# Dilated attention written out step by step, its values stored and loaded in dilated order, its causal zeroing on Pool

**Profiler page.** How to read it: one execution, slowest core, us unless ns; L and a number is a source line. 1 busy time by engine, 2 the same in 40 slices (tenths; PEclk the granted TensorE clock), 3 DMA queues, 4 the chain that set the end, 5 groups by cost and what they waited for, 6 DMA issues and landing times. The chain is left out here.

```text
span 1796.4 us, 28703 instructions
## 1 busy us (share of the span) xinstructions
PE 1452.8 (81%) x9626; PEld 865.3 (48%) x9655; DVE 899.3 (50%) x2074; ACT 559.6 (31%) x1061; POOL 272.0 (15%) x236
## 2 busy tenths in 40 slices
PE   7597978689983079999964468998989959899997
PEld 4266656446553067878743341342434224444544
DVE  2455545133335545445457657675756043636353
ACT  2022322311123333333331320454545721212121
POOL 0000000000007723333046210000000010000000
PEclk9588989889995589999976675898989989999999
DMA  4914040020406735445133056123220040000000
GB/s 151 162 65 48 5 45 1 6 90 12 158 0 192 276 117 149 137 136 147 53 120 99 24 82 101 72 24 37 31 30 1 1 191 1 12 0 12 0 12 12
DMA packets 69648, 126.25 MB, mean 70 GB/s; under 512 B 8561, under 2 KB 52538, under 8 KB 68282
## 3 DMA queue, kind: packets, MB, share of 16 engines
q1 hardware_dynamic: 60730, 111.45, 24.9%
q0 software_dynamic: 3072, 8.39, 1.4%
q10 hardware_dynamic: 5760, 5.25, 0.8%
HBM read 86.72 MB, written 38.01 MB: 69 GB/s over the span
## 5 line engine op out<-in xcount | busy, mean ns | idle before, releaser
L2256 DVE CUSTOM_DVE_ANT_0 c_masked<-c_bank,c_masks 128x512 f32<-128x512 f32 x256 | 165.5, 689 | 74.6 <-PE c_bank L2132 74.0
L2232 ACT ACTIVATE c_probs<-c_score 128x512 f32<-128x512 f32 x256 | 145.6, 602 | 109.6 <-PE c_score L2161 102.7
L1395 PE MATMUL e_h<-e_xh,m_wh 128*128 128x128 f16 x640 | 129.1, 225 | 0.0
L1395 PE MATMUL e_h<-e_xl,m_wh 128*128 128x128 f16 x640 | 126.6, 221 | 0.0
L1395 PE MATMUL e_h<-e_xh,m_wl 128*128 128x128 f16 x640 | 126.4, 221 | 0.0
L2132 PE MATMUL c_bank<-c_ks,c_qs 65*128 65x512 f16 x256 | 113.0, 447 | 7.6 <-PEq L47 5.6
L2449 DVE CAST f_high<-f_hf 128x512 bf16<-128x512 f32 x96 | 44.4, 463 | 144.7 <-ACT f_hf L2430 143.6
L1447 ACT ACTIVATE e_hf<-e_h,e_b_in 128x128 f32<-128x128 f32 x320 | 91.3, 369 | 75.3 <-PE e_h L1395 75.2
L640 DVE TENSOR_REDUCE a_mx<-a_bank 128x4 f16<-128x512 f32 (+2 forms) x192 | 82.3, 466 | 60.3 <-PE a_bank L485 58.1
L2160 PE MATMUL c_score<-c_masks,ident 128*128 128x512 f16 x256 | 101.0, 395 | 10.6 <-DMA c_ks<-k_parts 9.9
L1406 PE MATMUL e_y<-m_wh,e_hh 128*128 x320 | 89.8, 280 | 19.7 <-issue 15.0
(11 more groups left out here) (368 smaller groups left out, 2976.7 us busy)
## 6 DMA issues: line engine op xcount, KB each, us to landing
g_raw<-in_moe_w SPq DMA_DIRECT2D x32, 512.0 KB, 4.8
e_raw<-in_ffn_w SPq DMA_DIRECT2D x32, 352.0 KB, 3.3
ffn_high<-e_raw_high SPq DMA_DIRECT2D x32, 176.0 KB, 1.9
ffn_low<-e_raw_low SPq DMA_DIRECT2D x32, 176.0 KB, 1.9
f_wl<-ffn_low SPq DMA_DIRECT2D x1, 5632.0 KB, 22.8
x_slots<-x_zeros SPq DMA_DIRECT2D x1, 5120.0 KB, 17.7
e_xt<-x_slots SPq DMA_DIRECT2D x40, 128.0 KB, 2.0
y_slots<-e_y ACTq DMA_DIRECT2D x40, 128.0 KB, 3.4
```

The lines of the kernel that those rows point to most:

```text
L1395: last = pe.matmul(hb[half * GROUPS + g][:, n * P:(n + 1) * P], weights(ws, base + (c * HID + hc * P), P), xs[:, half, c * P:(c + 1) * P], ...
L2232: act.activation(probs[:, n % 2, h, :], score[p % SCORE_BANKS][:, :], ACT.Exp).then_inc(exp_done.sem, 1)
L2256: dve.tensor_tensor_reduce(masked[:, u % 2, :], banks[u % MAX_BANKS][:, :], mask_q[:, t, :], 1.0, MASKED, ALU.add, ALU.max, mx[:, t, h:h + ...
```

**Timings so far.**

| what | value |
|---|---|
| median of 3 runs | 1797.91 us (1794.61 to 1812.21) |
| the profiled execution, its own time and span | 1799.26 us, span 1796.4 us |
| PE busy | 1452.8 us (81%), 9626 instructions |
| DVE (Vector) busy | 899.3 us (50%) |
| ACT (ScalarE) busy | 559.6 us (31%) |
| POOL busy | 272.0 us (15%), 236 instructions |
| DMA packets | 69648, 126.25 MB |
| projection of q and k | from 19.6 us |
| first maximum of the attention | 67.45 us |
| last copy of the attention's normalised output | 354.33 us, 0.59 us long |

**Reference program.**

```python
def _branch(q, k, v, w, r):
    n_seg, eff = (t // w, w // r)
    h = jnp.arange(h_)
    idx = (h % r)[:, None] + jnp.arange(eff)[None, :] * r
    pos = jnp.arange(n_seg)[None, :, None] * w + idx[:, None, :]
    ...
    scores = jnp.einsum('bhsid,bhsjd->bhsij', qg, kg)
    scores = jnp.where(causal, scores, jnp.finfo(scores.dtype).min)
    m = scores.max(-1, keepdims=True)
    p = jnp.exp(scores - m)
    s = p.sum(-1, keepdims=True)
    o = jnp.einsum('bhsij,bhsjd->bhsid', p, vg) / s
    lse = m[..., 0] + jnp.log(s[..., 0])
    ...
outs, lses = zip(*[_branch(q, k, v, w, r) for w, r in SEGMENTS])
m = L.max(0)
wts = jnp.exp(L - m)
y = (wts[..., None] * O).sum(0) / wts.sum(0)[..., None]
...
x = _layernorm(x + y @ o_w + o_b, axis=-1)
```

**Modification.** The value projection moves into the first stage (`first_projection`, written out instead of looped), which stores the values, widened with ones, to DRAM; `Values.load` brings one sequence's values back in the order of the three branches, with heads reordered so that each load reads whole runs. The attention is written out as one row of 4 x 28 steps of one unit; the work that ends a batch has steps of its own behind it, which are steps of the next batch too. The transposed scores have no causal matmul; Pool zeroes the later keys in the exponentials with a select. There are three score banks and six buffers of exponentials, and a unit is weighed four steps after its scores. `Settled`, which a later stage used already, replaces `Norm`. Cut to its core:

```diff
+HEAD_ORDER = (0, 2, 1, 3)
+def head_slot(h):
+    return 4 * HEAD_ORDER.index(h % 4) + h // 4
+class Values:
+    LOADS = 16 * 9
+    def __init__(self, ctx, nc, dram):
+        self.dram = dram
+        self.ve = [ctx.enter_context(nc.sbuf_tensor(f"a_ve{n}", [P, BLOCKS, H, 2 * DH], F32)) for n in range(2)]
+        self.stored = [ctx.semaphore(f"a_v_stored{n}") for n in range(B)]
+        self.loaded = [ctx.semaphore(f"a_v_loaded{n}") for n in range(B)]
+    def load(self, sp, i):
+        ve, done = self.ve[i % 2], self.loaded[i]
+        rows = self.dram[i * SEQ:(i + 1) * SEQ, :, :]
+        sp.wait_ge(self.stored[i], 16 * TILES)
+        sp.dma_start(ve[:, 0:TILES, :, :], rows.rearrange("(j p) h d -> p j h d", p=P)).then_inc(done, 16)
+        for j in (4, 5):
+            for odd in range(2):
+                heads = slice(8 * odd, 8 * odd + 8)
+                src = rows[(j - 4) * 256:(j - 3) * 256, heads, :].rearrange("(p two) h d -> two p h d", two=2)[odd]
+                sp.dma_start(ve[:, j, heads, :], src).then_inc(done, 16)
+        for q in range(4):
+            heads = slice(head_slot(q), head_slot(q) + 4)
+            src = rows[:, heads, :].rearrange("(p four) h d -> four p h d", four=4)[q]
+            sp.dma_start(ve[:, 6, heads, :], src).then_inc(done, 16)
...
+def first_projection(nc, k, wq, wk, wv, bias, bv, q_dram, k_dram, stacks, values):
+        @block.tensor
+        def _(pe):
+            for i in range(B):
+                cols = slice(i * SEQ, (i + 1) * SEQ)
+                for j in range(NM):
+                    w, m = (wq, j) if j < KD else (wk, j - KD)
+                    if i >= 1:
+                        pe.wait_ge(lo_ready.sem, lo_ready.at(i - 1, j + 1))
+                    for c in range(KD):
+                        last = pe.matmul(ps[j][:, :], w[:, c, m * P:(m + 1) * P], k["xT"][:, c, cols], start=(c == 0), stop=(c == KD - 1))
+                    last.then_inc(product_done.sem, 1)
+                for t in range(TILES):
+                    tok = slice(i * SEQ + t * P, i * SEQ + (t + 1) * P)
+                    if i >= 1:
+                        pe.wait_ge(v_kept.sem, v_kept.at(i - 1, t + 1))
+                    for c in range(KD):
+                        last = pe.matmul(pv[t][:, 0:D], k["xT"][:, c, tok], wv[:, c, :], start=(c == 0), stop=(c == KD - 1))
+                    last.then_inc(v_done.sem, 1)
...
+                if i >= 1:
+                    dve.wait_ge(values.stored[i - 1], 16 * TILES)
+                for t in range(TILES):
+                    dve.wait_ge(v_done.sem, v_done.at(i, t + 1))
+                    dve.tensor_tensor(vx[:, t, :, 0:DH], pv[t][:, 0:D].rearrange("p (h d) -> p h d", d=DH),
+                                      bv[:, :].rearrange("p (h d) -> p h d", d=DH), ALU.add).then_inc(v_kept.sem, 1)
...
+            def store_values(i):
+                sp.wait_ge(ones_set, TILES)
+                for t in range(TILES):
+                    sp.wait_ge(v_kept.sem, v_kept.at(i, t + 1))
+                    at = i * SEQ + t * P
+                    sp.dma_start(values.dram[at:at + P, :, :], vx[:, t, :, :]).then_inc(values.stored[i], 16)
+            for half in range(2):
+                stacks.set_edges(sp, k["edges"], half)
+            for i in range(B):
+                store(i)
+                if i < 2:
+                    sp.wait_ge(stored[i].sem, stored[i].at(0, 16 * 2 * NM))
+                    stacks.load(sp, i, i)
+                store_values(i)
+                if i >= 1:
+                    if i - 1 < 2:
+                        values.load(sp, i - 1)
+            for n in range(2):
+                sp.wait_ge(stored[n].sem, stored[n].at(1, 16 * 2 * NM))
+            sp.wait_ge(values.stored[B - 1], 16 * TILES)
...
+PROBS = 6
+WEIGH_LATER = 4
+SCORE_BANKS = 3
+UNITS = QUADS * BLOCKS
+MAX_FIRST, MAX_PER_STEP = 8, 2
+def quad_step(g, later):
+    return BLOCKS * g + BLOCKS - 1 + WEIGH_LATER + later
+KEEP_AT = {quad_step(g, 1): g for g in range(QUADS)}
+TURN_U_AT = {quad_step(g, 2): g for g in range(QUADS)}
+DIVIDE_AT = {quad_step(g, 3): g for g in range(QUADS)}
+TURN_Y_AT = {quad_step(1, 5): 0, quad_step(3, 4): 1}
+KEEP_Y_AT = {quad_step(1, 6): 0, quad_step(3, 5): 1}
+OUT_AT = {quad_step(3, 6): 0, quad_step(3, 8): 1}
+ADD_AT = {quad_step(3, 7): 0, quad_step(3, 9): 1}
+BIAS_AT, SETTLE_AT = quad_step(1, 0), quad_step(3, 10)
+APPLY_AT = quad_step(3, 12)
+TURN_X_AT = {quad_step(3, 13): 0, quad_step(3, 15): 1}
+KEEP_X_AT = {quad_step(3, 14): 0, quad_step(3, 16): 1}
+MAXIMA_DONE = MAX_FIRST + UNITS // MAX_PER_STEP
+FIRST_BRANCHES_AT, KEEP_FIRST_AT, LAST_BRANCH_AT = MAXIMA_DONE, MAXIMA_DONE + 1, MAXIMA_DONE + 2
+LAST_STEP = (B - 1) * UNITS + max(KEEP_X_AT)
...
+            for i in range(B):
+                sp.wait_ge(m_best.sem, m_best.at(i, 2))
+                sp.dma_start(stacks.q[i % 2][MAX_ROW:ROWS, :, :], mt[:, :]).then_inc(m_row[i % 2].sem, 16)
+                if 1 <= i < B - 1:
+                    sp.wait_ge(t_done.sem, t_done.at(i - 1, UNITS))
+                    stacks.load(sp, i + 1, (i + 1) % 2)
+                    sp.wait_ge(exp_read.sem, exp_read.at(i - 1, UNITS))
+                    values.load(sp, i + 1)
...
+            def past_only(s):
+                part = probs[:, s % PROBS, :, :]
+                pool.wait_ge(exp_done.sem, s + 1)
+                pool.affine_select(out=part, in_=part, compare_op=ALU.is_ge, fill=0.0, base=0, pattern=[[0, 4], [1, P]],
+                                   channel_multiplier=-1).then_inc(exp_kept.sem, 1)
+            for s in range(LAST_STEP + 1):
+                if s < B * UNITS:
+                    past_only(s)
+                for i, _ in each_task({BIAS_AT: 0}, s):
+                    bias(i)
+                for i, _ in each_task({SETTLE_AT: 0}, s):
+                    norm.pool(pool, i)
...
+            def scores(s):
+                i, g, j = s // UNITS, s % UNITS // BLOCKS, s % BLOCKS
+                if s % UNITS == 0:
+                    pe.wait_ge(m_row[i % 2].sem, m_row[i % 2].at(i // 2, 16))
+                if s >= SCORE_BANKS:
+                    pe.wait_ge(exp_done.sem, s - SCORE_BANKS + 1)
+                bank = score[s % SCORE_BANKS]
                 for m in range(4):
                     h = 4 * g + m
                     c = block_columns(j, h)
+                    last = pe.matmul(bank[:, m * P:(m + 1) * P], stacks.kk[i % 2][0:ROWS, h, c], stacks.q[i % 2][0:ROWS, h, c],
+                                     start=True, stop=True, skip_group_check=True)
+                last.then_inc(t_done.sem, 1)
+
+            def weighted(s):
+                i, g, j = s // UNITS, s % UNITS // BLOCKS, s % BLOCKS
+                if s % UNITS == 0:
+                    pe.wait_ge(values.loaded[i], values.LOADS)
+                if j == 0 and s // BLOCKS >= 2:
+                    pe.wait_ge(y_kept.sem, s // BLOCKS - 1)
+                pe.wait_ge(exp_kept.sem, s + 1)
+                for m in range(4):
+                    h = 4 * g + m
+                    last = pe.matmul(u_bank[g % 2][32 * m:32 * m + 32, block_columns(j, h)], values.ve[i % 2][:, j, head_slot(h), :],
+                                     probs[:, s % PROBS, m, :], start=(j == 0), stop=(j == BLOCKS - 1), skip_group_check=True)
+                last.then_inc(exp_read.sem, 1)
+
...
+            for s in range(LAST_STEP + 1):
+                if s < B * UNITS:
+                    scores(s)
+                for n, (i, u) in enumerate(max_units(s)):
+                    if u == 0:
+                        stacks.wait_loaded(pe, i, i % 2)
+                    maximum(i, u)
+                if 0 <= s - WEIGH_LATER < B * UNITS:
+                    weighted(s - WEIGH_LATER)
+                for i, g in each_task(TURN_U_AT, s):
+                    turn_u(i, g)
+                for i, c in each_task(TURN_Y_AT, s):
+                    turn_y(i, c)
+                for i, two in each_task(OUT_AT, s):
+                    project(i, two)
+                for i, kk in each_task(TURN_X_AT, s):
+                    turn_x(i, kk)
+                i, u = s // UNITS + 1, s % UNITS
+                if i < B and u == FIRST_BRANCHES_AT:
+                    first_branches(i)
+                if i < B and u == LAST_BRANCH_AT:
+                    last_branch(i)
...
+            for s in range(LAST_STEP + 1):
+                if s < B * UNITS:
+                    act.wait_ge(t_done.sem, s + 1)
+                    if s >= PROBS:
+                        act.wait_ge(exp_read.sem, s - PROBS + 1)
+                    act.activation(probs[:, s % PROBS, :, :].rearrange("p m c -> p (m c)"), score[s % SCORE_BANKS][:, :],
+                                   ACT.Exp).then_inc(exp_done.sem, 1)
+                for i, g in each_task(KEEP_AT, s):
...
+            for s in range(LAST_STEP + 1):
+                for i, u in max_units(s):
+                    maximum(i, u)
+                for i, g in each_task(DIVIDE_AT, s):
```

(157 more changed lines are left out.)

300 lines of the change are left out of this document (114 added, 186 removed).

**Outcome.** Change in run time: +0.65%.

The changed kernel takes 1813.53 us (median of 16 runs, 1801.82 to 1823.95) against 1799.37 us for the kernel before (16 runs, 1794.61 to 1812.21). The ratio is 1.0065, with a 95% interval of 1.0048 to 1.0082: slower by about 12 us by that ratio, where 48 us less were forecast. The profiled execution took 1801.82 us, the fastest of the 16, so its trace shows the least of the loss. PE's mean granted clock is on record for every execution: in this one it was 0.862, the highest of the 16, in the middle of them 0.854, and in the two slowest 0.848 and 0.850. So what the trace doesn't show of the loss goes with the clock.

The account below looks back on a forecast made before the run. Transfers were taken to bound the start, then PE's order of work, with gaps. The part was to end at 303 us instead of 355, 52 less, 4 given back: 1750 us, range 1710 to 1787.

Parts of the forecast that it names:

- the sum: End of the attention part: 141 + 3x39 + 21 + 12 + 12 for two stack waits is 303 us, against 355 before.
- The values' way through DRAM: In the first stage: 4 MB of value stores and 3.6 MB of value loads added before the stage ends.
- The start: Before the first score: 15.7 MB at about 180 GB/s end near 111 us, first score at 141 us, against 109.26.
- the length of the batches: Attention loop: a batch with maxima 39 us (24, 14 steps of 0.75, about 5); the last 21 plus a tail of 12.
- The drain of a batch: At batch borders: turning, output and normalisation fall inside the next batch, saving about 15 us over three borders.
- The wait for the next stack: At batch borders: the 8.15 us wait stays, since its load starts at the same event; 12 us for two waits.
- Clock and contention: Allowance on the whole forecast: 4 us given back from the 52 us saved.
- The select: On Pool in the attention: 112 selects of 128x512 added, 0.75 us each with waits; the existing one took 625 ns.
- the way to slower that was named: Select on f32 in place costs 1.8 us, 112 take 202 us, kernel at 1820 us; slower by over 1% had 0.08.
- The causal matmuls: Before transposed scores: 112 matmuls removed, 44.7 us busy but overlapped, so about 25 us of PE saved.

**Why the prediction was wrong.**

**The main cause.** The first score comes 28 us later, as the prediction nearly had it, but the loop of four batches became only 22.5 us shorter (224.9 us instead of 247.4), where the sum had 162 us for it. Two costs that stand against the gain were shown by leaving them out. The values' way through DRAM costs 30 us (left out: 0.9897 of the kernel before instead of 1.0065), 21 of them before the first maximum, which came at 103.9 us with them, at 83.0 without them, and at 67.5 in the kernel before. That cost was in the sum. The loads of the stacks of the third and fourth batch cost 36 us (left out: 0.9862), and only 12 us of waits for them were in the sum. The kernel before has these loads too, with waits of 16.3 us; the changed kernel, with a shorter loop between their start and their use, waits 27.3 us for them. With both left out the kernel took 0.9779 of the time before, 1763.8 us. So even without either it did not reach the 1750 us that were forecast for the change with both in it: the batches themselves are longer than the sum had them.

**The start was priced rightly.** The prediction added the value stores and loads to a stretch that was already full of transfers and had the first score at 141 us; it came at 137.2. The one rate that it used, about 180 GB/s, fits the mean of 195 GB/s from 20 to 104 us, but that is a mean of two very different ones, 117 while the stacks load and 379 behind them: the values' 7.6 MB cost 21 us, half of what they would at 180 GB/s, and the rest of the delay came with the change even without them. It was the gain set against the start that wasn't there.

**The step that failed** is the length of the batches: 39 us for one with maxima, 21 for the last and a tail of 12. The batches took 45.1, 61.8, 61.8 and 56.2 us; the forecast was 39, 45, 45 and 33, with 6 us of stack wait in each of the middle ones. The misses are 6, 17, 17 and 23 us, less 4 at the start: 59 us, which is the difference between 303 and 362 us for the end of this part (the last 1.4 us, from the last copy to the next stage's first load, the sum left out). Three terms are behind it:

- The drain of a batch (turning back, two output projections of 1.99 us, two turns of x) was expected to fall inside the next batch, as a gain of 15 us over three borders, and a batch's sum had about 5 us beside its steps. It fell there, but its matmuls run on the same PE in the same order. With no stack waits and at full clock a middle batch took 45 us, not 39 (45.3 and 45.6 us in the run without reloads). Its 28 steps were even cheaper than forecast, 14 of 1.57 us and 14 of 0.69, so 31.6 us; the other 13.7 are what the sum had at 5. The last batch has the third drain and its own tail: from its last weighing at 342 us to the next stage it takes 20 us, not 12.
- The wait for the next stack was kept, at 12 us for two. The load stands behind the same two events in both kernels, the row of maxima and the end of the batch's scores, but the loop had become shorter between them and the first use. Before, the row came last (153.5 us); the load was issued at 154.1 us and PE wanted it at 166.6, 12.6 us later, behind a value projection and an output projection; in the changed kernel the scores come last, and it is issued at 182.6 and wanted at 190.2, 7.6 us later, behind eight short steps. The two waits were 27.3 us instead of 16.3, and behind each the matmuls ran at 0.63 instead of 0.38 us for 6 to 8 us. By leaving the reload out the whole is 36 us.
- Clock and contention were given 4 us. The lower clock cost about twice that in the first batch alone. Before, the value projection stood between the first maxima and the first scores, and the granted clock rose to 1.00 within it, at 101 us, 8 us before the first score. The change moved it away; the steps that follow the first score are sparser, with 32-column weights and no causal matmul, and the clock stayed at 0.50, 1.2 GHz, for 22 us with PE busy throughout, and for 43 us in three of the other traces. With a block of 16 f32 matmuls put there, read by nothing and 9.4 us long, the stretch from the first score to the second batch's took 34.9 us instead of 43.6 in the traces and the kernel 13 us less by its ratio, and its runs spread over 5 us instead of 22. In the last batch the clock fell again, behind a wait of PE of 2.35 us for ScalarE: it was at the lower level for about 7 us in the changed kernel's trace, and for some 17 without reloads, where that batch took 63.8 us instead of 57.1. The kernel before has such a fall too, of about 7 us. The Trainium skill, page "TensorE: Matmul & The Clock Gate", section "HAM oscillation — how this bites in real kernels", says that waits for transfers between pieces of work drop PE to its lower clock and each next piece starts there. The trace agrees at both stack waits (0.63 us behind waits of 14.14 and 13.14 us, 0.38 later).

**What held.** The select was as cheap as the existing one: 634 ns against the 625 taken from it, and PE waited 0.4 us for it in all; the way to slower that was named, a select of 1.8 us, did not come; no row of the kernel before had that figure. The causal matmuls were worth 0.22 us each: with them back, a step without maxima took 0.91 us instead of 0.69. But the kernel as a whole was no slower for them (ratio 1.0046 against 1.0065), in part since the clock came back 5 us behind the first score: the first batch was 2 us shorter, although the whole part was 5 us longer in the trace.

**What stays open.** Why the clock's return is 22 to 24 or 43 us behind the first score for the same work. The traces show these values, and that it is 5 us or none with denser work; they don't show what decides between the others. The changed kernel has one trace, of its fastest run; how the 12 us more of its middle run divide among these stretches is known only by the mean clock (0.854 against 0.862). What makes the first maximum 15.6 us late even without the values' transfers wasn't tried.

**What to carry to other kernels.**

Moving work off the busiest engine is worth only what the next wait lets through: a faster loop reaches its buffers sooner, so for each load ask not only which event starts it but how much work is left between that event and the first use. A dense piece of matmuls in front of a sparse stretch may be what keeps TensorE at its full clock; before moving it away, look at the granted clock on both sides of it. Loads that the next stage doesn't need at once should stand behind the transfers that this stage's end waits for: that order alone was worth 19 us here, 10 of them seen at the first maximum.

**What the runs showed of the hardware.**

- PE, busy in every one of the 5 us windows from 140 to 160 us, was granted half the clock until 159 us; in the run without reloads the same work had it until 180 us. Being busy alone doesn't bring the clock back soon.
- A short wait can cost the clock: behind 2.35 us of waiting for ScalarE the granted clock was 0.67 and 0.65 in the next two windows of 5 us, and 0.58 over 20 us in the run without reloads.
- The mean granted clock of an execution tells runs of one kernel apart: 1801.82 us at 0.862, 1813.55 at 0.851, 1823.95 at 0.850.
- The loads of the stacks, runs of 1 KB into 16 partitions each, filled the transfer engines (share 1.13) at 117 GB/s. The first stage's later transfers, q and k stores with runs of 1 KB and value stores and loads with runs of 0.5 to 2 KB, all over 128 partitions, filled them at 379 GB/s, as this window of the changed kernel shows:

```profile
80.00:100.00 20.00, 6.61 (x16) 5.02 (x16) 5.47 (x12) 0.00 (x0) 0.00 (x0) 0.59 1.07 379
```

  So the length of a run is not what makes the stacks slow; that it is the few partitions wasn't tried. The Trainium skill, page "DMA: Bandwidth & Descriptors", section "Specifications", gives 512 B as the least transfer for line rate. The window agrees with it; the stacks, twice that long and at a third of the rate, show that it isn't enough.
- Work that nothing reads made a kernel faster by 0.7% and its time steadier.
